# Cross-attention of a gated block in two offset groups of heads, the softmax shift inside the score matmul, and the queues of five engines reordered

### What is the reference?

```python
x = x + tanh(g_xattn[0]) * xattn0(ln(x), ctx, mask)            # softmax(where(mask, clip(q k / 4, -100, 100), -inf)) v
x = x + tanh(g_ffn[0])   * tanh(ln(x) wo.T + c_final uo.T + bo)  # c_final: f, i, g gated cell scanned over the 32 samples, c = f c + i g
x = x + tanh(g_xattn[1]) * xattn1(ln(x), ctx, group, mask)     # (softmax(q k / 4 + neg) * group_prob) v
x = x + tanh(g_ffn[1])   * (self_attention(ln(x)) + top-2-of-8 experts(ln(x)))
```

### What was edited?

The shift goes into four more rows of the stack in stages 0 and 1 too (by a copy to SBUF and a DMA on ScalarE's queue), and `shifted` and `sel` go. The heads are done in two groups of four units: units 0 to 3 get maxima, shift, scores and exponential in step m, units 4 to 7 get their maxima in step m and their scores, exponentials and products in step m+1. In stage 0 one VectorE instruction with a floor and the mask as an upper bound replaces the clip, and it writes to SBUF; the mask matmul goes there. POOL normalises stage 1's rows. The queue of every engine in stages 0 and 1 is written anew. Stage 2 keeps its order.

```diff
-            def clip(m, u):
-                dve.wait_ge(raw_made.sem, raw_made.at(0, m, u + 1))
-                dve.tensor_scalar(score[0:S2, u % 2, :], score[0:S2, u % 2, :], CLIP, -CLIP,
-                                  ALU.min, ALU.max).then_inc(clipped.sem, 1)
+            def clip(slot, m, u):
+                dve.wait_ge(scores_made.sem, scores_made.at(0, m, u + 1))
...
+                dve.scalar_tensor_tensor(probs[0:S2, u % NPR, :].rearrange("p (a q) -> p a q", a=2),
+                                         score[0:S2, u % 2, :].rearrange("p (a q) -> p a q", a=2), FLOOR - CLIP,
+                                         mask_k[0:S2, slot, :].unsqueeze(1).to_broadcast([S2, 2, S]),
+                                         ALU.max, ALU.min).then_inc(clipped.sem, 1)
...
+            def move_half(L, slot, m, g):
+                half = PAIRS // 2
+                act.wait_ge(shift_t_ready.sem, shift_t_ready.at(L, m, g + 1))
+                act.dma_start(q_stack[STACK:SHIFTED, slot, half * g:half * (g + 1)].bitcast(F32),
+                              shift_t[0:H, g, :].bitcast(F32)).then_inc(shift_moved.sem, 16)
...
             def exponential(L, m, u):
+                at = probs[0:KQ[L], u % NPR, :]
+                if L == 0:
+                    act.wait_ge(clipped.sem, clipped.at(0, m, u + 1))
+                    act.activation(at, at, ACT.Exp, scale=SCALE).then_inc(probs_ready.sem, 1)
+                    return
...
-                depth = SHIFTED if L == 2 else STACK
                 for par in range(2):
                     ins = mm(score[0:kq, u % 2, par * S:(par + 1) * S],
-                             k_stack[0:depth, slot, par, ...], q_stack[0:depth, slot, j, :],
-                             start=par == 0, stop=L == 2)
+                             k_stack[0:SHIFTED, slot, par, ...], q_stack[0:SHIFTED, slot, j, :],
+                             start=par == 0, stop=L != 1)
...
-            def shifted(u):
-                j, _ = unit(0, u)
-                for par in range(2):
-                    ins = mm(score[0:S2, u % 2, par * S:(par + 1) * S], sel[:, 2 * j + par, 0:S2], shift_t[:],
-                             start=False, stop=par == 1)
-                return ins
...
+            def second(L, slot, m, u, before):
+                g, i = divmod(u, 4)
+                read = clipped if L == 0 else probs_ready
+                if i == 0:
+                    pe.wait_ge(shift_moved.sem, shift_moved.at(L, m, 16 * (g + 1)))
+                if i == 0 and L == 1:
+                    pe.wait_ge(mask_k_ready.sem, mask_k_ready.at(1, m))
+                if i < 2 and before is not None:
+                    pe.wait_ge(tops_read.sem, tops_read.at(L, before, u - 1 if g else u + 7))
+                else:
+                    pe.wait_ge(read.sem, read.at(L, m, u - 1))
+                ins = stacked(L, slot, u)
+                if L == 1:
+                    ins = masked(slot, u)
+                ins.then_inc(scores_made.sem, 1)
```

On POOL in stage 1:

```diff
+            def normalised(L, p):
+                pool.wait_ge(rstd_ready.sem, rstd_ready.at(L, p))
+                pool.wait_ge(xt_made.sem, xt_made.at(L, p - 1))
+                pool.sem_inc(passed, 1)
+                normal(xn, x2 if L == 1 else x_in, mv, rstd).then_inc(xn_ready.sem, 1)
...
+                    load_mask(1, p)
+                    spread_root(1, p)
+                    normalised(1, p)
```

More of the change, by code:

```diff
@@ L28 @@
 CLIP = 100.0 / SCALE
+FLOOR = 20.0 / SCALE
 MASKED = 998244352.0 / SCALE
@@ L681, in cross_body @@
                 if n is not None:
[L682 to L683 removed]
+                    rows_turned(0, n)
+                    high(0, n, k_made, kh_ready, khl, 0, "bk", S2)
+                if r is not None:
+                    cell_rows_turned(r)
+                if l is not None:
+                    exponential(0, l, 4)
                 if n is not None:
[L685 removed]
@@ L692, in cross_body @@
[L692 to L701, removed]
+                    shift_half_turned(0, m, 0)
@@ new lines, in first_layer @@
+                if l is not None:
+                    exponential(0, l, 7)
+                if m is not None:
+                    move_half(0, slot, m, 0)
+                if l is not None:
+                    attended_half(0, l, 0)
+                    attended_half(0, l, 1)
+                if r is not None:
+                    gate(r, 1)
+                if m is not None:
+                    shift_half_turned(0, m, 1)
+                if l is not None:
+                    turned_back(0, l)
@@ L879, in shift @@
-                link(dve.tensor_copy(high, heads))
+                parts = shift_hl[:].rearrange("p t (a part j) -> p t a part j", a=2, part=2)
+                heads = top2[:].rearrange("p t (j a) -> p t a j", a=2)
+                link(dve.tensor_copy(parts[:, :, :, 0], heads))
+                dve.wait_ge(dve_chain, chain.at())
+                dve.tensor_tensor(parts[:, :, :, 1], heads, parts[:, :, :, 0].bitcast(F32),
+                                  ALU.subtract).then_inc(shift_ready.sem, 1)
@@ new lines, in shift_half @@
+            def shift_half(L, m, g):
+                half = slice(PAIRS * g, PAIRS * (g + 1))
+                parts = shift_hl[:, :, H * g:H * (g + 1)].rearrange("p t (a part j) -> p t a part j", a=2, part=2)
+                heads = top2[:, :, half].rearrange("p t (j a) -> p t a j", a=2)
+                dve.wait_ge(tops_read.sem, tops_read.at(L, m, 4 * (g + 1)))
+                if L == 0:
+                    link(dve.tensor_scalar(top2[:, :, half], top[:, :, half], -1.0, FLOOR, ALU.mult, ALU.min))
+                    dve.wait_ge(dve_chain, chain.at())
+                    link(dve.tensor_scalar(top2[:, :, half], top2[:, :, half], -CLIP, None, ALU.max))
+                else:
+                    link(dve.tensor_scalar(top2[:, :, half], top[:, :, half], -1.0, None, ALU.mult))
+                dve.wait_ge(shift_t_made.sem, shift_t_made.at(L, m - 1, g + 1))
@@ L890, in group @@
+            def group(slot, m, u):
                 dve.wait_ge(probs_ready.sem, probs_ready.at(1, m, u + 1))
@@ new lines, in first_layer @@
+            def first_layer(slot, m, n, l, r, p):
+                if m is not None:
+                    maximum(0, m, 0)
+                    maximum(0, m, 1)
+                    maximum(0, m, 2)
+                if r is not None:
+                    cell_rows(r)
+                if m is not None:
+                    maximum(0, m, 3)
+                if l is not None:
+                    clip(1 - slot, l, 4)
+                if r is not None:
+                    cell_rows_low(r)
+                if m is not None:
+                    shift_half(0, m, 0)
+                if l is not None:
+                    clip(1 - slot, l, 5)
+                if n is not None:
+                    queries_low(0, n)
+                if l is not None:
+                    clip(1 - slot, l, 6)
+                    clip(1 - slot, l, 7)
+                if n is not None:
+                    keys_low(0, n)
+                if p is not None:
+                    stats_of(0, p)
+                if m is not None:
+                    maximum(0, m, 4)
+                    maximum(0, m, 5)
+                    maximum(0, m, 6)
+                    maximum(0, m, 7)
+                if l is not None:
+                    attended(0, l, tiles=(0,))
+                if m is not None:
+                    shift_half(0, m, 1)
+                if l is not None:
+                    attended(0, l, tiles=(1,))
+                if m is not None:
+                    clip(slot, m, 0)
+                    clip(slot, m, 1)
+                    clip(slot, m, 2)
+                if p is not None:
+                    normalised(0, p)
+                if n is not None:
+                    values(0, 1 - slot, n)
+                if l is not None:
+                    add_bias(0, l)
+                    add_rows(0, l)
+                    cell_stats(l)
+                if m is not None:
+                    clip(slot, m, 3)
@@ new lines, in second_layer @@
+            def second_layer(slot, m, n, l, r, p):
+                if m is not None:
+                    maximum(1, m, 0)
+                    maximum(1, m, 1)
+                    maximum(1, m, 2)
+                if n is not None:
+                    keys_low(1, n)
+                if m is not None:
+                    maximum(1, m, 3)
+                    shift_half(1, m, 0)
+                if l is not None:
+                    group(1 - slot, l, 4)
+                if n is not None:
+                    queries_low(1, n)
+                if l is not None:
+                    group(1 - slot, l, 5)
+                    group(1 - slot, l, 6)
+                    group(1 - slot, l, 7)
+                if m is not None:
+                    maximum(1, m, 4)
+                    maximum(1, m, 5)
+                    maximum(1, m, 6)
+                    maximum(1, m, 7)
```

(158 more changed lines are left out.)

487 lines of the change are left out of this document (265 added, 222 removed).

### What does the profiler show before the change?

How to read it: one execution, slowest core, us unless ns; L and a number is a source line. 1 busy time by engine, 2 the same in 40 slices (tenths; PEclk the granted TensorE clock), 3 DMA queues, 4 the chain that set the end, 5 groups by cost and what they waited for, 6 DMA issues and landing times.

```text
span 3084.4 us, 62785 instructions
## 1 busy us (share of the span) xinstructions
PE 2758.0 (89%) x19784; PEld 2124.8 (69%) x19784; DVE 2018.7 (65%) x4484; ACT 1267.6 (41%) x2724; POOL 1038.6 (34%) x1176
## 2 busy tenths in 40 slices
PE   3899899899899866999999999499999999999998
PEld 2687787787787764776776776366766676666665
DVE  4656656656656634777777776466666666666665
ACT  1333333333333322343343343155555555555554
POOL 2233433433433324444444442122222222222221
PEclk8999999999999988999999999699999999999999
DMA  5343343343343305566566564354445444444442
GB/s 150 104 107 92 104 108 89 105 110 90 105 109 90 90 21 146 159 162 163 158 162 164 157 163 110 103 107 101 93 103 107 99 96 104 106 96 96 107 106 53
DMA packets 215661, 346.29 MB, mean 112 GB/s; under 512 B 63816, under 2 KB 174576, under 8 KB 203184
## 3 DMA queue, kind: packets, MB, share of 16 engines
q1 hardware_dynamic: 181360, 250.51, 33.8%
q0 software_dynamic: 30288, 92.08, 10.7%
q10 hardware_dynamic: 3952, 2.93, 0.4%
HBM read 219.56 MB, written 124.78 MB: 112 GB/s over the span
## 4 chain that ended last, share of the span: by engine, by line
PE 73%; DVE 13%; issue 8%; DMA 2%; ACT 2%; POOL 2%; SPq 1%; DVEq 0%; ACTq 0%; POOLq 0%
PE score L1124 26%; PE dense L1124 20%; PE work L1124 14%; PE o_ps L1124 10%; DVE top L858 6%; DVE qhl L833 2%; PE work L1136 2%; PE dense L1362 1%; DVE score L885 1%; ACT probs L654 1%; PE work L1254 1%; DVE by_layer L895 1%; DVE xn L825 1%; ACT att_n L720 1%; DMA k_stack<-k_d 1%
## 5 line engine op out<-in xcount | busy, mean ns | idle before, releaser
L654 ACT ACTIVATE probs<-score 120x512 f32<-120x512 f32 (+1 forms) x1024 | 601.6, 599 | 769.6 <-PE score L1124 760.6
L858 DVE TENSOR_REDUCE top<-score 128x4 f32<-128x480 f32 (+1 forms) x1024 | 661.0, 669 | 356.7 <-PE score L1124 348.2
L1124 PE MATMUL score<-k_stack,q_stack 96*128 96x240 f32 (+1 forms) x1536 | 484.1, 389 | 30.8 <-DVE top L858 20.9
L1124 PE MATMUL dense<-parts_w,turned_parts 128*128 128x512 f32 (+1 forms) x1920 | 490.8, 375 | 0.5 <-DVE att L907 0.5
L1124 PE MATMUL score<-q_stack,k_stack 96*120 96x256 f32 (+1 forms) x2048 | 443.6, 304 | 1.0 <-ACT shift_t L668 0.5
L1124 PEld LDWEIGHTS score<-q_stack,k_stack 96*120 96x120 f32 (+1 forms) x2048 | 319.5, 186 | 139.9 <-issue 78.7
L885 DVE TENSOR_SCALAR score<-score 120x512 f32<-120x512 f32 x256 | 175.5, 697 | 328.5 <-PE score L1124 328.5
L1124 PEld LDWEIGHTS score<-k_stack,q_stack 96*128 96x128 f32 x1536 | 297.1, 195 | 106.4 <-DVE top L858 63.8
L1124 PEld LDWEIGHTS dense<-parts_w,turned_parts 128*128 128x128 f32 x1920 | 325.2, 189 | 57.2 <-issue 13.0
L1124 PE MATMUL dense<-turned_parts,parts_w 128*128 128x256 f32 x2304 | 313.6, 286 | 7.5 <-POOL turned_parts L505 7.5
L1124 PE MATMUL score<-shift_t,sel 128*120 128x256 f32 x1024 | 300.5, 375 | 0.0
(11 more groups left out here) (168 smaller groups left out, 4398.7 us busy)
## 6 DMA issues: line engine op xcount, KB each, us to landing
q_d<-qhl SPq DMA_DIRECT2D x192, 256.0 KB, 2.2
q_stack<-q_d SPq DMA_DIRECT2D x96, 512.0 KB, 4.8
q_stack<-q_d SPq DMA_DIRECT2D x96, 256.0 KB, 5.5
k_stack<-k_d SPq DMA_DIRECT2D x192, 128.0 KB, 7.4
k_stack<-k_d SPq DMA_DIRECT2D x384, 60.0 KB, 5.4
x_d<-y SPq DMA_DIRECT2D x64, 256.0 KB, 2.2
x_in<-x_d POOLq DMA_DIRECT2D x64, 256.0 KB, 3.2
x_res<-x_d POOLq DMA_DIRECT2D x64, 256.0 KB, 3.1
```

The source lines that it names most:

```text
L654: act.activation(probs[0:KQ[L], u % NPR, :], score[0:KQ[L], u % 2, :], ACT.Exp, scale=SCALE)\
L858: dve.tensor_reduce(top[:, t, heads * j:heads * (j + 1)], score[:, u % 2, 0:heads * keys].rearrange("p (h k) -> p h k", h=heads), AX.X, AL ...
L1124: return pe.matmul(dst, lhs, rhs, start=start, stop=stop, skip_group_check=True)
```

### What were the times without the change?

| | us |
|---|---|
| median of three runs (lowest 3,082.95, highest 3,085.48) | 3,085.02 |
| the profiled execution | 3,086.2 |
| its span | 3,084.4 |
| TensorE (PE) busy | 2,758.0 (89%) |
| VectorE (DVE) busy | 2,018.7 (65%) |
| ScalarE (ACT) busy | 1,267.6 (41%) |
| GpSimd (POOL) busy | 1,038.6 (34%) |

### What was predicted before the run?

The prediction took TensorE to bound the first two stages. Removed matmuls (177 us) and filled idle time (80 us) made 257 us less, of which it took 245: 2840 us, between 2760 and 2940 us.

### Faster or slower?

Run time went up by 0.85%.

The changed kernel takes 3,111.22 us (median of four runs, 3,107.23 to 3,116.77) against 3,085.25 us before: the ratio is 1.0085, 95% interval 1.0066 to 1.0103. It is slower by about 26 us, which is less than 1% but clear of the scatter of the runs; 245 us less had been forecast.

What follows compares the result with a forecast made beforehand.

Steps and rivals of the forecast that it cites:

- The step that failed: Second stage: TensorE is the bound, busy 670 of 720 us, so 1.9 us a step of removed matmuls shortens the time.
- has room for the rows: POOL, first two stages: it can take on the rows; no time was charged for this.
- The counter-case: New queues circle from shift through copy and DMA to exponential: first stage over 33 us, second 1.5 longer, 3,140 us; slower 0.06.
- The shift's DMA was hidden: First two stages: the shifts' DMA into the stack lies behind four maxima and two groups of products, so it should be hidden.
- The removed matmuls: TensorE, first two stages: shift matmuls and the first stage's mask matmuls go, saving 117 + 60 = 177 us over 32 steps each.
- The first term: First stage: removing mask and shift matmuls takes 8 x 0.455 = 3.65 us a step from TensorE, 117 us.
- The second: Second stage: removing shift matmuls takes 8 x 0.235 = 1.9 us a step from TensorE, 60 us.
- The two groups of heads: First two stages: other samples' work fills part of TensorE's idle time, 2 and 0.5 us a step, 80 us.

### Why was the prediction wrong?

**The main cause.** In the second attention stage the new POOL queue issues the load of the next sample's context as the last thing of each step, while the new TensorE queue needs that context for its key projection near the head of the next one. Behind the issue lies a transfer of 4.2 us. The issue itself comes behind row normalisations that wait, through VectorE, for TensorE's work late in the same step, so load and step wait for each other in a circle. TensorE stood idle 150.5 us for it in 29 waits, 5.2 us a step, and the granted clock of the stage fell to 0.88. With that one issue moved ahead of POOL's reciprocal root (the kernel with the early context, below) the kernel took 2,899.7 us, 211.5 us less than the changed kernel and 6% less than the kernel before (ratio 0.9401, 0.9385 to 0.9417). The change's own idea was good for some 185 us; the place of one load cost more than that.

**The step that failed.** The prediction took TensorE as the bound of the second stage too, so that what is taken out of TensorE's work there would come off the time. It put the new POOL queue at nothing because POOL "has room for the rows", from its busy share, and it had no term for a load. In its place the runs showed a TensorE that is busy only 77% of that stage and a step that grew from 22.69 to 27.81 us, set by the context's late load. Busy share says nothing about order. An engine with room still executes its queue as written, and the load stood behind the reciprocal root, 2.4 us of row normalisation and three loads, though its buffer had been free for some 10 us (TensorE's value projection ended at 1,369.2 us, the load was issued at 1,378.8 us). The Trainium skill, "TensorE: Matmul & The Clock Gate", lists in the table at its head that ScalarE, VectorE and GpSimd take their queues strictly in order; this trace agrees, with the load issued at 1,378.8 us behind all that work. In the code of the change `load_ctx` goes from the third place in POOL's step to the last, and `keys` goes from behind all first scores to a place near the head of TensorE's step. Read together, that is the circle. With the load put last in the old kernel, where the key projection stands in the middle of TensorE's step, a step grew by only 0.8 us (one run, 3,114.4 us), so it takes both, the load last and the projection first.

**The counter-case.** A circle of in-order queues was named, but through the shift's copy and DMA, with a first stage that stays over 33 us a step and a second one 1.5 us longer. Measured were 27.96 us and 5.1 us longer, so that its time (3,140 us) lies near the measured 3,111 us is luck. The shift's DMA was hidden, as the prediction also said: TensorE waited 0.5 us in all for it over both stages of the changed kernel. The chances given to a time that does not fall, 0.02 for the same and 0.06 for slower, were too small for a change that writes every queue anew.

**The rows on POOL.** Moving them back to VectorE alone gave 27 us (3,083.9 us), since POOL then waited 3.4 us in front of the same load, for VectorE's output ahead of the residual's load. With the context early, the same move gave 4.6 us, within the intervals. So no cost of POOL's rows by themselves can be measured; they delayed what stood behind them.

**The removed matmuls.** The prediction took 3.65 and 1.9 us a step out of TensorE, from the distance at which matmuls follow each other and not from their listed length. With those matmuls alone left out of the old kernel, a step of the first stage fell by 3.58 us and one of the second by 1.14 us, 155 us in all (2,929.9 us). The first term was right to 2%. The second was too large: 60% of it came out. TensorE's new wait for ScalarE's exponential, 0.3 us a step, is a part of what is missing; the rest stays open.

**The two groups of heads.** They were given 2 and 0.5 us a step. Beside the old kernel without the matmuls, the kernel with the early context is shorter by 1.13 us in the first stage (29.07 to 27.94 us) and 0.09 us in the second (21.55 to 21.46 us). So 80 us of the forecast were 38 us by the steps, and 30 us by the times of the two kernels (2,929.9 and 2,899.7 us). This is the worth of all else in the change, VectorE's mask and the new queues too; no run tries the two groups alone. The first stage itself came out at 27.96 us a step, near the 27.5 us that the prediction named. By the mean step it fell by 4.7 of the 5.65 us forecast, so most of the miss lies in the second stage.

**The sum.** Removed matmuls, 146 us over 31 steps (4.72 us a step), and 38 us for the regrouping make 184 us; the kernel with the early context is 185 us below the old one. The two times by themselves split the same 185 us into 155 and 30. The late load takes 211.5 us: 197 in the 31 steps of the second stage, 13 between the last of them and the end. What is left is the 26 us that were measured.

**The clock.** The granted clock of the second stage fell from 0.99 to 0.88 in the changed kernel and was 0.98 with the context early, so it followed from the idle time. It is part of the price: the step shortened by 6.35 us with the early load, of which 5.2 us were idle; the eight matmuls behind the gap alone gave another 1.0 us (2.06 us against 1.05 us).

### What carries over to other kernels?

When queues are written anew, follow every load from the instruction that frees its buffer to the issue and on to its first user, and compare the two places: a free buffer whose load stands last in one queue while its user stands first in another can make a circle, whatever the busy shares say. Here it was enough to put the load ahead of work that waits for other engines. When a rewrite bundles many moves, time the arithmetic alone first (here the removed matmuls, 155 of some 185 us), for then a kernel that comes out at no gain shows at once that something has been given back.

### What did the hardware show that was not expected?

**One idle gap in a step slows TensorE behind it.** Windows of the changed kernel around one gap (start:end, length, busy us of TensorE, its weight loads, VectorE, ScalarE and POOL with instructions, then the granted clock, the DMA share and GB/s):

```profile
1371.00:1377.70 6.70, 5.96 (x44) 3.96 (x43) 5.74 (x13) 2.71 (x6) 5.52 (x6) 1.00 0.67 108
1377.70:1383.10 5.40, 0.06 (x1) 0.00 (x0) 0.87 (x2) 0.00 (x0) 2.70 (x3) 0.94 0.79 257
1383.10:1388.00 4.90, 4.86 (x18) 4.32 (x19) 1.90 (x5) 0.61 (x2) 0.00 (x0) 0.50 0.00 0
1388.00:1391.00 3.00, 3.00 (x15) 2.27 (x18) 1.04 (x3) 1.13 (x3) 0.00 (x0) 0.78 0.00 0
1391.00:1398.00 7.00, 6.91 (x74) 4.39 (x67) 5.00 (x9) 3.71 (x8) 3.46 (x3) 1.00 0.51 157
```

Behind 5.4 idle microseconds the clock is at 0.50, the 1.2 GHz level, and back at 1.00 in the last window. Eight matmuls of the key projection take 2.06 us there and 1.05 us in the kernel with the early context. The Trainium skill, "TensorE: Matmul & The Clock Gate", section "HAM oscillation — how this bites in real kernels", describes the same pattern, a wait for a transfer before each burst of matmuls; this trace agrees.

**VectorE beside POOL.** The same 128x256 normalisation on VectorE took 0.41 us (median) in a kernel where POOL waited for it before it updated the cell, and 1.34 us in the kernel with the early context, where POOL's cell update ran beside it; with that update ahead of POOL's loads it was 1.42 us. A 128x16 operation on VectorE shows it within one trace, that of the kernel with the early context. Where it starts inside the last addition of POOL's update it takes 1.13 to 1.19 us and ends with that addition; elsewhere it takes 0.17 or 0.18 us:

```profile
643.56 1.28 POOL L523 TENSOR_TENSOR turned_parts<-cell,turned_parts 128x512 fp32r<-128x512 f32 x1
643.69 1.17 DVE L1055 TENSOR_SCALAR top<-top 128x16 f32<-128x16 f32 x1
626.70 0.17 DVE L1055 TENSOR_SCALAR top<-top 128x16 f32<-128x16 f32 x1
```

So VectorE's instruction stood until POOL's was done. The Trainium skill, "GPSIMD Engine Reference", section "1. Specifications", says that GpSimd shares its SBUF interfaces with VectorE, with contention for two kinds of VectorE instructions. The runs agree as far as these instructions go; whether they are of those kinds, and which part of the interface they meet on, no run here shows.
